# Attention in a language-model tower: every probability tile split in two, and 17 of 40 low halves formed on GpSimd

### What does this kernel compute?

```python
scores = jnp.einsum('bqhd,bkhd->bhqk', q, k) * SCALE      # B=1, S=2048, H=32, D=32
...
scores = jnp.where(causal[None, None], scores + bias[None], -jnp.inf)
attn = jax.nn.softmax(scores, axis=-1)
out = jnp.einsum('bhqk,bkhd->bqhd', attn, v).reshape(B, S, HIDDEN)
return out @ w_proj + b_proj
```

### What does the change do?

All 40 tiles are split. GpSimd forms 17 low halves a head instead of 8, and VectorE 23 instead of 28, one slot behind the exponential instead of two. The values are multiplied seven slots behind the scores instead of six, and in each slot ahead of the items instead of behind them. The rings of `pt`, `pt_h` and `pt_l` have 8, 10 and 8 buffers instead of 10, 9 and 9.

```diff
@@ -551,9 +551,11 @@
 
 
 
-    LAG = 6
-    RAW = 10
-    RING = 9
+    LAG = 7
+    SOON = 1
+    RAW = 8
+    RING = 10
+    LOWS = 8
     HALVES = 2
 
     def __init__(self):
@@ -579,9 +581,9 @@
         self.items = [(int(t), x) for t, x in sorted(timed, key=lambda y: y[0])]
         assert max(t for t, _ in self.items) < n
 
-        self.split = [i not in (4, 14, 24, 34) for i in range(n)]
-        assert sum(self.split) % self.RING == 0
-        self.low = [None if not x else "P" if i in (1, 6, 11, 17, 21, 26, 30, 37) else "D" for i, x in enumerate(self.split)]
+        self.split = [True] * n
+        assert sum(self.split) % self.RING == 0 and sum(self.split) % self.LOWS == 0
+        self.low = [None if not x else "P" if i in (3, 4, 5, 6, 9, 13, 14, 17, 22, 23, 25, 26, 28, 29, 31, 32, 33) else "D" for i, x in enumerate(self.split)]
 
     def pieces(self, u):
 
@@ -592,14 +594,14 @@
 
         return P * (QG * self.groups[x[1]] + x[2] + 1)
 
-    def ring(self, s):
-
-        return sum(self.split[:s]) % self.RING
-
-    def ring_before(self, h, s):
+    def ring(self, s, size=RING):
+
+        return sum(self.split[:s]) % size
+
+    def ring_before(self, h, s, size=RING):
 
         order = [i for i, x in enumerate(self.split) if x]
-        at = order.index(s) - self.RING
+        at = order.index(s) - size
         return (h, order[at]) if at >= 0 else (h - 1, order[at])
 
     def present(self, h):
@@ -673,7 +675,7 @@
         turned = [sb(f"turned{b}", [2 * HQ, P]) for b in range(2)]
         pt = [sb(f"pt{k}", [P, HALF]) for k in range(plan.RAW)]
         pt_h = [sb(f"pt_h{k}", [P, HALF], F32R) for k in range(plan.RING)]
-        pt_l = [sb(f"pt_l{k}", [P, HALF], F32R) for k in range(plan.RING)]
+        pt_l = [sb(f"pt_l{k}", [P, HALF], F32R) for k in range(plan.LOWS)]
         ot = [sb(f"ot{k}", [VS, HALF]) for k in range(2)]
         share = sb("share", [P, QG])
         osum = sb("osum", [P, QG, HD])
@@ -785,17 +787,20 @@
                                          pattern=[[1, P]], channel_multiplier=-1))
             pool.sem_inc(tables_made, 1)
 
+            def low(h, s):
+                _, g, k = plan.slots[s]
+                c = masked_columns(g, k)
+                r = plan.ring(s)
+                high_ready(pool, h, s)
+                before = plan.ring_before(h, s, plan.LOWS)
+                after(pool, pv_done, N * before[0] + before[1] + 1)
+                pool.tensor_tensor(pt_l[plan.ring(s, plan.LOWS)][:, c:], pt[s % plan.RAW][:, c:], wide(pt_h[r][:, c:]),
+                                   ALU.subtract).then_inc(low_p, 1)
+
             def period(h, _):
                 for s in range(N):
-                    if plan.low[s] != "P":
-                        continue
-                    _, g, k = plan.slots[s]
-                    c = masked_columns(g, k)
-                    r = plan.ring(s)
-                    high_ready(pool, h, s)
-                    before = plan.ring_before(h, s)
-                    after(pool, pv_done, N * before[0] + before[1] + 1)
-                    pool.tensor_tensor(pt_l[r][:, c:], pt[s % plan.RAW][:, c:], wide(pt_h[r][:, c:]), ALU.subtract).then_inc(low_p, 1)
+                    if plan.low[s] == "P":
+                        low(h, s)
             heads(pool, period)
 
         @block.vector
@@ -866,10 +871,10 @@
                 _, g, k = plan.slots[s]
                 c = masked_columns(g, k)
                 r = plan.ring(s)
-                before = plan.ring_before(h, s)
+                before = plan.ring_before(h, s, plan.LOWS)
                 high_ready(dve, h, s)
                 after(dve, pv_done, N * before[0] + before[1] + 1)
-                dve.tensor_tensor(pt_l[r][:, c:], pt[s % plan.RAW][:, c:], wide(pt_h[r][:, c:]), ALU.subtract).then_inc(low_d, 1)
+                dve.tensor_tensor(pt_l[plan.ring(s, plan.LOWS)][:, c:], pt[s % plan.RAW][:, c:], wide(pt_h[r][:, c:]), ALU.subtract).then_inc(low_d, 1)
 
             first = plan.period(-1)
             for _, x, n, d in first:
@@ -890,7 +895,7 @@
                     for half in range(2):
                         if more and plan.last_piece[half] + 1 == s:
                             w_high(h + 1, half)
-                    low(*back(h, s, 2, N))
+                    low(*back(h, s, plan.SOON, N))
                     for t, x, n, d in items:
                         if t == s and x[0] == "output":
                             share_out(h - x[2], x, d)
@@ -900,7 +905,7 @@
                         if more and plan.last_piece[half] + 1 == s:
                             w_low(h + 1, half)
             heads(dve, period)
-            for s in range(N - 2, N):
+            for s in range(N - plan.SOON, N):
                 low(H - 1, s)
             for i, (x, n, d) in enumerate(tail(plan)):
                 dve.wait_ge(o_made, NG * (H - 1) + x[1])
@@ -1044,7 +1049,7 @@
                     high_ready(pe, h, s)
                     pe.matmul(p_o[u % 2][0:VS, c:], vs[b][:, k, 0:VS], pt_h[r][:, c:], start=first, stop=False)
                     low_ready(pe, h, s)
-                    last = pe.matmul(p_o[u % 2][0:VS, c:], vs[b][:, k, 0:VS], pt_l[r][:, c:], start=False, stop=final)
+                    last = pe.matmul(p_o[u % 2][0:VS, c:], vs[b][:, k, 0:VS], pt_l[plan.ring(s, plan.LOWS)][:, c:], start=False, stop=final)
                 else:
                     after(pe, exp_done, N * h + s + 1)
                     last = pe.matmul(p_o[u % 2][0:1 + HD, c:], wide(vs[b][:, k, VS:VC]), pt[s % plan.RAW][:, c:], start=False, stop=final)
@@ -1058,10 +1063,10 @@
                 items = plan.period(h)
                 for s in range(N):
                     key_scores(h, b, s)
+                    weigh(back(h, s, plan.LAG, N)[0], b if s >= plan.LAG else (b + 2) % 3, back(h, s, plan.LAG, N)[1])
                     for i, (t, x, n, _) in enumerate(items):
                         if t == s:
                             item(h, b, i, x, n, plan.buffer(h, i))
-                    weigh(back(h, s, plan.LAG, N)[0], b if s >= plan.LAG else (b + 2) % 3, back(h, s, plan.LAG, N)[1])
             heads(pe, period)
             for s in range(N - plan.LAG, N):
                 weigh(H - 1, (H - 1) % 3, s)
```

### What does the profiler show before the change?

One profiled execution on the slowest core, in us unless ns is written; L12 is line 12 of the kernel. 1 busy time (PEld: TensorE's weight loads), 2 busy tenths in 40 slices (PEclk: granted clock), 3 DMA queues, 4 the chain that ended last, 5 costly groups with the idle time before them and its releaser, 6 DMA issues. The chain is left out here.

```text
span 2710.9 us, 42747 instructions
## 1 busy us (share of the span) xinstructions
PE 2486.7 (92%) x11776; PEld 1702.7 (63%) x11776; DVE 1801.2 (66%) x3106; ACT 1351.4 (50%) x2944; POOL 476.5 (18%) x433
## 2 busy tenths in 40 slices
PE   7699999999589999999999999999999989998999
PEld 5577777777455555555555555555555547876887
DVE  6722222222289989898989898989898964435544
ACT  2211111111058777787778787878787871102010
POOL 5300000000012122222212221212222223211211
PEclk9999999999779999999999999999999999998999
DMA  5534433433523131212222221213131112112000
GB/s 169 152 126 133 133 118 124 132 126 102 134 51 73 37 73 36 66 43 62 47 52 57 47 62 42 67 37 72 37 72 37 37 39 79 46 40 94 39 31 39
DMA packets 70151, 200.60 MB, mean 74 GB/s; under 512 B 10460, under 2 KB 27868, under 8 KB 63708
## 3 DMA queue, kind: packets, MB, share of 16 engines
q1 hardware_dynamic: 62952, 174.90, 22.9%
q0 software_dynamic: 7040, 24.12, 3.2%
HBM read 122.15 MB, written 76.32 MB: 73 GB/s over the span
## 5 line engine op out<-in xcount | busy, mean ns | idle before, releaser
L922 ACT ACTIVATE pt<-p_t 128x512 f32<-128x512 f32 (+3 forms) x1280 | 696.5, 545 | 300.5 <-PE p_t L1028 165.1
L812 DVE TENSOR_REDUCE top<-p_s 128x1 f32<-128x1024 f32 (+7 forms) x768 | 685.9, 904 | 127.0 <-PE p_s L978 88.3
L927 ACT ACTIVATE pt_h<-p_t 128x512 fp32r<-128x512 f32 (+3 forms) x1152 | 633.9, 550 | 0.0
L872 DVE TENSOR_TENSOR pt_l<-pt,pt_h 128x512 fp32r<-128x512 f32 (+3 forms) x896 | 614.6, 703 | 18.8 <-ACT pt_h L927 12.2
L1025 PE MATMUL p_t<-qs,ks 100*128 100x512 f32 (+3 forms) x1280 | 522.1, 409 | 19.4 <-ACT pt_h L927 15.9
L798 POOL TENSOR_TENSOR pt_l<-pt,pt_h 128x512 fp32r<-128x512 f32 (+2 forms) x256 | 302.7, 1182 | 1196.5 <-ACT pt_h L927 1026.0
L978 PE MATMUL p_s<-ks,qs 100*128 100x512 f32 (+3 forms) x1280 | 421.3, 399 | 72.8 <-DVE top L812 47.3
L1045 PE MATMUL p_o<-pt_h,vs 128*65 128x512 f32 (+3 forms) x1152 | 448.1, 389 | 0.0
L1025 PEld LDWEIGHTS p_t<-qs,ks 100*128 100x128 f32 x1280 | 244.0, 191 | 288.3 <-ACT pt_h L927 199.7
L1047 PE MATMUL p_o<-pt_l,vs 128*65 128x512 f32 (+3 forms) x1152 | 422.1, 367 | 0.0
L99 PE MATMUL p_y<-xh,wq_h 128*128 128x512 f32 x768 | 306.3, 399 | 28.3 <-DVE y L511 18.6
(11 more groups left out here) (158 smaller groups left out, 2999.7 us busy)
## 6 DMA issues: line engine op xcount, KB each, us to landing
v_scratch<-v_out SPq DMA_DIRECT2D x32, 784.0 KB, 3.6
vs<-v_scratch SPq DMA_DIRECT2D x32, 784.0 KB
qs<-qh_scratch SPq DMA_DIRECT2D x64, 256.0 KB
ks<-kh_scratch SPq DMA_DIRECT2D x64, 256.0 KB
wq_raw<-in_w_qkv POOLq DMA_DIRECT2D x24, 512.0 KB, 4.2
h_scratch<-w_row SPq DMA_DIRECT2D x16, 512.0 KB, 4.6
qh_scratch<-y_h SPq DMA_DIRECT2D x32, 256.0 KB, 2.8
ql_scratch<-y_l SPq DMA_DIRECT2D x32, 256.0 KB, 3.3
```

The source lines that it names most:

```text
L812: dve.tensor_reduce(top[:, t, c // CHUNK:c // CHUNK + 1], p_s[buf][:, 0:width], AX_X, ALU.max).then_inc(item_used, 1)
L872: dve.tensor_tensor(pt_l[r][:, c:], pt[s % plan.RAW][:, c:], wide(pt_h[r][:, c:]), ALU.subtract).then_inc(low_d, 1)
L922: act.activation(pt[s % plan.RAW][:, c:], p_t[s % 2][:, c:], ACT.Exp).then_inc(exp_done, 1)
L927: act.activation(pt_h[r][:, c:], p_t[s % 2][:, c:], ACT.Exp).then_inc(high_made, 1)
```

### How long did it take before?

| what | us |
|---|---|
| median of 3 runs | 2711.47 (2707.97 to 2712.0) |
| profiled execution, its own time | 2712.7 |
| its span | 2710.9 |
| TensorE busy (with modelled ends) | 2486.7 (92%) |
| VectorE busy | 1801.2 (66%) |
| ScalarE busy | 1351.4 (50%) |
| GpSimd busy | 476.5 (18%) |

### What did the forecast say?

The prediction took VectorE, coupled to TensorE through two score buffers, to set the pace. VectorE's kept 0.5 us and about 0.5 us from the order were together taken as 0.7 us a head, 23 us, giving 2688 us, range 2648 to 2722.

### What happened to the run time?

Slower: a run takes 1.4% more time than it did.

The changed kernel takes 2749.1 us (median of 4 runs, 2746.6 to 2752.0) against 2711.3 us for the kernel before: the ratio is 1.0142, with a 95% interval of 1.0125 to 1.016. It is slower by 37.9 us, or 1.2 us for each of the 32 heads, and lies outside the predicted range. The profiled execution has a span of 2744.5 us.

A forecast was written before the change was run, and what follows sets the result against it.

The forecast's parts named there:

- issuing the values first: TensorE's order in a slot: it can work about 0.5 us in slots where it now waits for VectorE.
- the overlap as random: VectorE's subtractions beside GpSimd's, busy 43%: at random overlap they stretch by half instead of a fifth, returning nearly all 3.8 us.
- VectorE's relief of 3.8 us a head: VectorE loses four full subtractions and one narrower, 3.8 us at the present means; 0.5 us kept after contention with GpSimd.
- The prediction's own way to the slower side: Contention on nearly every GpSimd subtraction, with ScalarE's unbroken split tiles, lengthens a head 0.6 us, to 2731 us; slower: 0.22.
- ScalarE's two additional microseconds a head: Two full and two half exponentials added on ScalarE, 2.0 us a head, from 36 to 38 of 46, still under VectorE.
- set the pace: In the attention, VectorE, busy 89% and coupled to TensorE through two score buffers, sets the pace.
- the four float32 products: Four float32 products a head removed from TensorE, a full one 1.05 us; with fast replacements, 0.7 to 1.3 us saved.
- its 0.7 us: The total gain taken for each head of the attention: 0.7 us, 23 us in all.
- The two fast products: On TensorE, the two products replacing one full float32 product take at most 0.78 us by their means.

### Why was the prediction wrong?

**The main cause.** The kernel became slower because TensorE now multiplies the values before it computes the score pieces, and this makes VectorE's two-input operations begin beside GpSimd's subtractions, which hold them up. With TensorE's old order inside a slot and everything else of the change kept, the kernel took 2587.8 us, against 2749.1 with the whole change and 2711.3 before. With GpSimd's subtractions cut to 32 columns, so that there is almost nothing to collide with, it took 2570.3 us in the new order and 2574.2 us in the old one. So the order shows no price of its own, only that of the overlap it brings. Between 1200 and 2000 us TensorE waits 3.8 us in each head of 47.2 us for VectorE's row maxima (65.0 us in 16.9 heads), and its own work takes 41.3 us a head. With the old order a head takes 41.7 us, these waits are gone, and the same work takes 39.5 us, at a granted clock of 0.98 instead of 0.94.

**How the order does it.** GpSimd starts when ScalarE's exponentials of its slot are done, and those follow TensorE's scores, which the order does not hold back. VectorE first reads the slot's item (a piece of the next head's scores, or an output), and only then makes its subtraction. With the values first, the item reaches VectorE two matmuls later (about 0.5 us by their starts), and what VectorE does behind it can move back against GpSimd. In slot 8 that is what is seen: VectorE's output multiplication starts 0.32 us ahead of GpSimd's subtraction of slot 9 with the old order, and 0.23 us behind it with the new one. It takes 0.28 us in the first case and 1.38 us in the second. In the changed kernel GpSimd's pair of subtractions starts 0.18 us ahead of VectorE's pair, which then takes 3.33 us; with the old order it starts 0.81 us behind, and VectorE's pair takes 1.28 us. That shift, 0.99 us, is twice what the two matmuls of one slot explain, which suggests that VectorE comes to these slots late already. Putting the order back in some slots bears this out in part: the old order in only slots 8 to 16 of 40 gave 2653.1 us and also shortened the collision of slots 22 and 23 from 3.3 to 2.4 us, while the old order in slots 20 to 24 alone, around that collision, left it at 3.3 us (2770.3 us). But with the old order in slot 8 alone (2721.5 us) the multiplication came back to 0.28 us, while the two later collisions were only about 0.3 us shorter and a new one appeared. No single late start makes them all.

**The step that failed.** The prediction said that issuing the values first lets TensorE work about 0.5 us in slots where it waited for VectorE, and booked that as gain. It has the wrong sign: the same half microsecond helps to move VectorE into GpSimd's way, and the order cost 5.0 us a head (161 us over 32 heads). In each head TensorE came to wait 2.6 us in one place. In the head that was read closely its granted clock was 1.00 in the 5 us stretch before the one with that wait, and 0.50 (1.2 GHz) in the one behind it. Between 1200 and 1600 us the clock was 0.94 instead of 0.98.

**The contention was seen, but as an average.** The prediction took the overlap as random, worked out that VectorE's relief of 3.8 us a head would nearly all go back, and kept 0.5 us. That term was nearly right in size: VectorE's busy time a head is 41.2 us against 41.0 before. It was so partly by luck. The subtractions stretched by a third (0.904 us against 0.68 alone) and not by half, and most of the rest went to an instruction that the prediction left out: the output multiplication, four times a head, rose from 0.287 to 0.655 us. But an overlap in a fixed order of work is not random; it falls in the same slots in every head, and TensorE's wait and the fall of the clock behind it were not in the sum. Under the old order the same 17 slots leave VectorE's full subtraction at 0.709 us instead of 0.904. The prediction's own way to the slower side named contention, at 2731 us, with ScalarE as its partner, and was 18 us short.

**What was right.** ScalarE's two additional microseconds a head did not keep the kernel slow: it is 88% busy in the kernel with the old order, at 2587.8 us. VectorE did set the pace: TensorE's largest new wait is for VectorE's row maxima. With the collisions away, the rest of the change took 124 us (4.6%) off the kernel before, more than any bound of the predicted range. Which of its parts earns that was not separated by a run; the new list of slots alone, in the kernel before, cost 12.9 us, with the output multiplication at 0.796 us under the old order of issue. Nor was it tried whether the other lags, of the values and of VectorE's subtractions, make the collisions.

**A term left out of the sum.** The prediction allowed 0.7 to 1.3 us of TensorE a head for the four float32 products, and then took its 0.7 us from VectorE's relief and the order alone, each of which it had put at 0.5 us. The two fast products were put at 0.78 us at most, from mean durations, which overlap. By their starts, a full float32 product holds TensorE 0.98 us (1512.68 to 1513.66 us in the kernel before) and the two fast ones 0.47 us (1510.28 to 1510.75 us in the kernel with the old order); for the narrower tile it is 0.55 and 0.24 us. With two of each a head, that is an estimate of 1.6 us a head, some 50 us in all. It is a good part of the 124 us, and in the changed kernel the waits and the lower clock hid it.

The Trainium skill, page "SBUF — State Buffer", section "Who interferes with whom", says that a VectorE instruction with two inputs in SBUF contends with a GpSimd instruction that reads SBUF, and that what the two share is an exclusive lock. The traces agree, in both directions: when GpSimd was first, VectorE's 0.29 us multiplication took 1.38 us; when VectorE's 0.68 us subtraction was first by 0.12 us, it kept its 0.68 us and GpSimd's took 1.71 us instead of 1.28. VectorE's reductions, which read scores from PSUM, were not held: a 1024-wide one took 1.21 to 1.23 us throughout.

### What carries over to other kernels?

When VectorE and GpSimd share work that reads two SBUF inputs, count not how much each has but when each starts: line up the starts so that VectorE's operation comes first, or put VectorE's PSUM reductions beside GpSimd's work. An order of issue on a third engine can decide this, so a change there has to be judged by the relative starts of the two, slot by slot and over the whole period: an order put back in a few slots removes one collision and can make another. If a new split of work brings nothing, run it once with the helper engine's work cut short, and look whether anything waits for that work: the difference tells how much of the loss is contention, though not what lines the two engines up.

### What did the runs show that was not expected?

- The order of two groups of instructions on TensorE, with the same work, was worth 161 us of 2749 (5.9%), and nothing that could be told from zero without GpSimd's long reads.
- Overlap is paid by whoever starts second, nearly in full. VectorE's multiplication started with 1.24 us of GpSimd's subtraction to run and took 1.09 us longer. GpSimd's subtraction started with 0.56 us of VectorE's to run and took 0.43 us longer. In the kernel before, an overlap of 0.44 us cost VectorE 0.30 us. Each time the price is 0.13 to 0.15 us less than the overlap.
- Every third head, where the program's loop over three heads turns, ScalarE sits idle 4.3 to 4.6 us in the changed kernel, and 4.2 to 4.6 us in it with the old order, with no wait that the profile shows. In the kernel with the old order:

```profile
1477.18 0.60 ACT L927 ACTIVATE pt<-p_t 128x512 f32<-128x512 f32 x1 [4.39 <-issue]
...
1478.32 0.79 PE L1030 MATMUL p_t<-qs,ks 100*128 100x512 f32 x1 [3.98 <-ACT pt_h L932]
```

TensorE waits 3.98 us behind it, at a granted clock of 0.63 in that stretch. In the kernel before TensorE waits only 1.6 to 1.9 us at this place, and in the changed one 3.8 to 4.1 us. Over the eight such turns in the trace that is an estimate of 18 us more, a cost that the prediction did not have and that the order does not change. What the idle time is was not tried.
